# A two-layer gated transformer block: data laid out by partition, and the last combination moved into the expert loop's phase

### What does this kernel compute?

```python
x = x + tanh(g_xattn[0]) * attention0(layernorm(x), ctx)     # 16 heads, causal, keys and values from ctx
x = x + tanh(g_ffn[0])   * experts0(layernorm(x))            # 16 experts; each takes its 64 best tokens of every batch
x = x + tanh(g_xattn[1]) * attention1(layernorm(x), ctx)     # 16 heads, masked, output projection
x = x + tanh(g_ffn[1])   * experts1(layernorm(x))            # 32 experts; each token takes its 4 best; plus a shared expert

# experts1, the part that ends the kernel
topk_w, topk_idx = top_k(softmax(x @ router_w), 4);  topk_w /= sum(topk_w)
act = silu(x @ w_gate[e]) * (x @ w_up[e])
routed = sum over the 4 chosen e of topk_w * (act @ w_down[e])
```

### What was edited?

Three things change.

1. **Layout.** Inputs, weights and DRAM rows are arranged so that one partition's share of a transfer is contiguous. x comes as [s, b, d]: a load of four batches is one piece of 4 KB a partition. The context comes as [p, b, k, s]: 4 KB in layer 0, 1 KB in layer 1. All weights come by partition (`by_partition`), 2 or 4 KB a partition; keys and values of layer 0 come as one weight. Rows of `x_dram` and `xn_dram` are numbered s * 16 + b, so that a partition's 16 batches are 16 KB in a row; rows of `ys_dram` are numbered (s * 16 + b) * 4 + k. The number lists follow (`first`, `rows`, `value`, `clipped`): the same instructions with other constants, one addition on DVE becomes a multiply-and-add.
2. **The last combination moves into `experts1_phase`'s block.** The wait for the scatters goes from POOL to SP, which then loads pairs of batches (1 MB, 8 KB a partition) through four buffers.
3. **Odd batches are summed on TensorE.** DVE keeps the even batch of each pair (four dependent weighted additions). For the odd batch ACT spreads the four weights on diagonals (`spread`), TensorE adds X times the identity and four diagonal matmuls in one bank, ACT copies the bank back to `X` and issues the store; SP issues the stores of the even batches.

```diff
-                sp.dma_start(r.X[:, part, :], a["x"][part, :, :].rearrange("b s d -> s b d")).then_inc(x_in[n], 16)
+                sp.dma_start(r.X[:, part, :], a["x"][:, part, :]).then_inc(x_in[n], 16)
...
-                for k in range(KD):
-                    sp.dma_start(cT[:, part, k, :], a["ctx_t"][part, k * 128:(k + 1) * 128, :].rearrange("b p s -> p b s")
-                                 ).then_inc(c_in[n], 16)
+                sp.dma_start(cT[:, part, :, :], a["ctx_p"][:, part, :, :]).then_inc(c_in[n], 16)
...
-            sp.dma_start(x_dram.rearrange("(b s) d -> s b d", s=S), r.X[:, :, :]).then_inc(stored, 16)
+            sp.dma_start(x_dram.rearrange("(s b) d -> s b d", b=B), r.X[:, :, :]).then_inc(stored, 16)
...
-                    src = a[name][bass.ds(e, 1), :, :].rearrange("o (k p) n -> p (o k) n", p=128)
-                    sp.dma_start(t[:, :].rearrange("p (k n) -> p k n", n=src.shape[2]), src).then_inc(w_in, 16)
+                    sp.dma_start(t[:, :], a[name][bass.ds(e, 1), :, :].rearrange("o p n -> p (o n)")).then_inc(w_in, 16)
...
-            sp.dma_start(r.X[:, :, :], x_dram.rearrange("(b s) d -> s b d", s=S)).then_inc(back, 16)
+            sp.dma_start(r.X[:, :, :], x_dram.rearrange("(s b) d -> s b d", b=B)).then_inc(back, 16)
...
-            iota(value[:, :, :], [[B * S, TOPK], [S, B]], 1, 1)
+            iota(value[:, :, :], [[1, TOPK], [TOPK, B]], TOPK * B, 1)
...
+            for v in range(NXT):
+                sp.wait_ge(y_out[v], 16 * len(range(v, PAIRS, NXT)))
+            rows = ys_dram.rearrange("(s n u k) d -> s n (u k d)", n=B // 2, u=2, k=TOPK)
+
+            def load_pair(n):
+                sp.dma_start(picked[n % NY][:, :, :, :].rearrange("p u k d -> p (u k d)"), rows[:, n, :]).then_inc(p_in[n % NY], 16)
+
+            for n in range(NY):
+                load_pair(n)
+            for n in range(B // 2):
+                sp.wait_ge(even_sb, n + 1)
+                if n + NY < B // 2:
+                    sp.wait_ge(odd_ps, n + 1)
+                    load_pair(n + NY)
+                sp.dma_start(out[2 * n, :, :], r.X[:, 2 * n, :]).then_inc(even_out, 16)
...
-            for v in range(NXT):
-                pool.wait_ge(y_out[v], 16 * len(range(v, PAIRS, NXT)))
...
+            for n in range(B // 2):
+                pe.wait_ge(p_in[n % NY], (n // NY + 1) * 16)
+                pe.wait_ge(diag_sb, n + 1)
+                if n >= 2:
+                    pe.wait_ge(odd_sb, n - 1)
+                nc.tensor.matmul(XT[n % 2][:, 0:D], r.ident[:, :], r.X[:, 2 * n + 1, :], start=True, stop=False)
+                for k in range(TOPK):
+                    last = nc.tensor.matmul(XT[n % 2][:, 0:D], diag[n % 2][:, k, :], picked[n % NY][:, 1, k, :],
+                                            start=False, stop=k == TOPK - 1)
+                last.then_inc(odd_ps, 1)
...
+            for n in range(B // 2):
+                act.wait_ge(odd_ps, n + 1)
+                nc.scalar.copy(r.X[:, 2 * n + 1, :], XT[n % 2][:, 0:D]).then_inc(odd_sb, 1)
+                if n + 2 < B // 2:
+                    spread(n + 2)
+                act.wait_ge(odd_sb, n + 1)
+                act.dma_start(out[2 * n + 1, :, :], r.X[:, 2 * n + 1, :]).then_inc(odd_out, 16)
...
+                for k in range(TOPK):
+                    last = nc.vector.scalar_tensor_tensor(
+                        out=r.X[:, 2 * n, :], in0=picked[n % NY][:, 0, k, :], scalar=w4[:, 2 * n, k:k + 1],
+                        in1=r.X[:, 2 * n, :], op0=ALU.mult, op1=ALU.add)
+                    if k < TOPK - 1:
+                        ch.link(last)
+                last.then_inc(even_sb, 1)
```

More of the change, by code:

```diff
@@ L400, in _ @@
             dve.wait_ge(zeroed, 10)
[L401 removed]
+            dve.wait_ge(w_in, 16 * 5)
             ch.link(nc.vector.tensor_scalar(bq[:, :], bq[:, :], DH ** 0.5, None, ALU.mult))
@@ L902, in _ @@
                     pool.wait_ge(made, h)
-                nc.gpsimd.iota(first[h * CAP:(h + 1) * CAP, :, :], pattern=[[S, HB], [0, E0]], base=h * HB * S,
+                nc.gpsimd.iota(first[h * CAP:(h + 1) * CAP, :, :], pattern=[[1, HB], [0, E0]], base=h * HB,
                                channel_multiplier=0, allow_small_or_imprecise_dtypes=True).then_inc(made, 1)
@@ L1019, in _ @@
             dve.wait_ge(turned_ps, 1)
-            nc.vector.tensor_tensor(rows[:, :, :].rearrange("p e j -> p j e"),
-                                    TURNED[0][:, 0:128].rearrange("p (j e) -> p j e", e=E0), first[:, :, :], ALU.add)
+            nc.vector.scalar_tensor_tensor(out=rows[:, :, :].rearrange("p e j -> p j e"),
+                                           in0=TURNED[0][:, 0:128].rearrange("p (j e) -> p j e", e=E0), scalar=float(B),
+                                           in1=first[:, :, :], op0=ALU.mult, op1=ALU.add)
             dve.wait_ge(turned_ps, 2)
@@ L1648, in _, with experts1_phase @@
             added(3)
-def experts1_phase(nc, r, a, tile_expert, tile_rows, tile_dest, xn_dram, ys_dram, wgu, wgu_in, xt, x_in):
+def experts1_phase(nc, r, a, w4, tile_expert, tile_rows, tile_dest, xn_dram, ys_dram, wgu, wgu_in, xt, x_in, out):
     NBUF = 3
@@ L1676, in experts1_phase @@
             "xt_ps", "xt_sb", "wt0_sb", "wt1_sb", "gu_ps", "sg_sb", "hid_sb", "ht_ps", "ht_sb", "y_ps", "y_sb"))
+        NY = 4
+        picked = [sb(f"picked{n}", [128, 2, TOPK, D]) for n in range(NY)]
+        diag = [sb(f"diag{n}", [128, TOPK, 128]) for n in range(2)]
+        p_in = [sem(f"p_in{n}") for n in range(NY)]
+        even_sb, diag_sb, odd_ps, odd_sb, chain = (sem(n) for n in ("even_sb", "diag_sb", "odd_ps", "odd_sb", "dve_chain"))
+        even_out, odd_out = sem("even_out"), sem("odd_out")
         XT, GU, HT, Y = r.banks[0:2], r.banks[2:4], r.banks[4:6], r.banks[6:8]
@@ L1810, in _, with spread @@
                     take_weights(t + NBUF + 1)
+            def spread(n):
+                if n >= 2:
+                    act.wait_ge(odd_ps, n - 1)
+                for k in range(TOPK):
+                    last = nc.scalar.activation(diag[n % 2][:, k, :], r.ident[:, :], ACT.Copy, scale=w4[:, 2 * n + 1, k:k + 1])
+                last.then_inc(diag_sb, 1)
+            spread(0)
+            spread(1)
+            for n in range(B // 2):
[5 more added lines that the diff above has]
+                act.dma_start(out[2 * n + 1, :, :], r.X[:, 2 * n + 1, :]).then_inc(odd_out, 16)
+            act.wait_ge(odd_out, 16 * B // 2)
         @block.vector
@@ L1856, in _ @@
                     take_weights(t + NBUF + 1)
[L1859 to L1883 removed]
             ch = Chain(dve, chain)
[L1885 to L1887 removed]
+            for n in range(B // 2):
+                dve.wait_ge(p_in[n % NY], (n // NY + 1) * 16)
                 for k in range(TOPK):
[L1889 to L1894 removed]
+                    last = nc.vector.scalar_tensor_tensor(
+                        out=r.X[:, 2 * n, :], in0=picked[n % NY][:, 0, k, :], scalar=w4[:, 2 * n, k:k + 1],
+                        in1=r.X[:, 2 * n, :], op0=ALU.mult, op1=ALU.add)
                     if k < TOPK - 1:
                         ch.link(last)
[L1898 to L1903 removed]
+                last.then_inc(even_sb, 1)
 def build(nc, a, out):
```

95 lines of the change are left out of this document (33 added, 62 removed).

### What did one profiled run look like?

How to read it: one execution, slowest core, us unless ns; L and a number is a source line. 1 busy time by engine, 2 the same in 40 slices (tenths; PEclk the granted TensorE clock), 3 DMA queues, 4 the chain that set the end, 5 groups by cost and what they waited for, 6 DMA issues and landing times. The chain is left out here.

```text
span 1438.6 us, 26031 instructions
## 1 busy us (share of the span) xinstructions
PE 1263.1 (88%) x8922; PEld 941.3 (65%) x8922; DVE 758.4 (53%) x1612; ACT 657.8 (46%) x1458; POOL 666.3 (46%) x631
## 2 busy tenths in 40 slices
PE   4999861999999999999999549999799999999970
PEld 2565541888888888888888437777656755555530
DVE  4777635444444444444444145666475245555547
ACT  2776731554554555554554216566231145555530
POOL 4222004366666666666664332221027837777750
PEclk9999965999999999999999869999689999999995
DMA  6333343344444444444443445400300047777758
GB/s 172 47 55 56 53 135 132 76 105 106 103 105 103 105 106 104 104 105 106 105 104 40 88 136 174 148 19 2 104 1 0 22 129 224 227 226 222 219 145 292
DMA packets 179027, 161.91 MB, mean 113 GB/s; under 512 B 79461, under 2 KB 141931, under 8 KB 178928
## 3 DMA queue, kind: packets, MB, share of 16 engines
q1 hardware_dynamic: 143504, 105.45, 25.8%
q0 software_dynamic: 32256, 52.46, 17.9%
q10 hardware_dynamic: 3168, 2.76, 0.6%
HBM read 122.86 MB, written 39.85 MB: 113 GB/s over the span
## 5 line engine op out<-in xcount | busy, mean ns | idle before, releaser
L1092 POOL DMA_INDIRECT x_dram<-e_y,rows x128 | 218.2, 1705 | 199.8 <-ACT e_y L1196 175.1
L1084 POOL DMA_INDIRECT e_xtok<-xn_dram,rows x128 | 125.8, 983 | 74.5 <-issue 38.4
L1125 PE MATMUL bank<-e_xg_hi,e_w_hi 128*128 128x512 f32 x512 | 158.9, 392 | 0.0
L1125 PE MATMUL bank<-e_xg_hi,e_w_lo 128*128 128x512 f32 x512 | 158.3, 390 | 0.0
L1125 PE MATMUL bank<-e_xg_lo,e_w_hi 128*128 128x512 f32 x512 | 158.1, 390 | 0.0
L1230 DVE TENSOR_TENSOR e_hid<-e_sg,bank 128x512 f32<-128x512 f32 x128 | 88.0, 688 | 126.2 <-PE bank L1125 92.2
L1186 ACT CAST e_hidden_hi<-e_hid 128x512 fp32r<-128x512 f32 x128 | 79.5, 621 | 160.9 <-DVE e_hid L1230 160.9
L1233 DVE TENSOR_TENSOR e_hidden_lo<-e_hid,e_hidden_hi 128x512 fp32r<-128x512 f32 x128 | 88.6, 692 | 87.9 <-ACT e_hidden_hi L1186 87.9
L1736 PE MATMUL bank<-e_wt,e_xT 128*64 128x384 f32 x640 | 118.5, 490 | 1.7 <-DVE e_wt L1818 1.7
L1710 POOL DMA_INDIRECT ys_dram<-e_yt,tile_dest x80 | 86.7, 1083 | 53.3 <-issue 33.2
L1125 PEld LDWEIGHTS bank<-e_xg_hi,e_w_lo 128*128 128x128 f32 x512 | 96.7, 189 | 20.3
(11 more groups left out here) (270 smaller groups left out, 2445.5 us busy)
## 6 DMA issues: line engine op xcount, KB each, us to landing
e_wd<-in_L_down SPq DMA_DIRECT2D x160, 192.0 KB
e_w<-in_L_ffn_w SPq DMA_DIRECT2D x48, 512.0 KB
wgu<-in_L_gate_up SPq DMA_DIRECT2D x8, 1536.0 KB, 7.4
c_y<-ys_dram SPq DMA_DIRECT2D x16, 512.0 KB, 7.9
X<-in_x SPq DMA_DIRECT2D x4, 512.0 KB, 8.0
b_cT<-in_ctx_t SPq DMA_DIRECT2D x8, 256.0 KB, 5.9
v_dram<-b_vtok SPq DMA_DIRECT2D x16, 128.0 KB, 1.8
b_vs<-v_dram SPq DMA_DIRECT2D x16, 128.0 KB, 3.5
```

What stands on the lines that cost most here:

```text
L1084: nc.gpsimd.indirect_dma_start(out=xtok[q][:, :], out_offset=None, in_=xn_dram[:, :], in_offset=bass.IndirectOffsetOnAxis(ap=rows[:, e, q: ...
L1092: nc.gpsimd.indirect_dma_start(out=x_dram[:, :], out_offset=bass.IndirectOffsetOnAxis(ap=rows[:, e, q:q + 1], axis=0), in_=y[q][:, :], in_ ...
L1125: last = nc.tensor.matmul(bank[f % 2][:, :], w[:, k * F0 + f * 128:k * F0 + (f + 1) * 128], x[:, k, h * SLOTS:(h + 1) * SLOTS], start=(w, ...
```

### How long did it take before?

| | |
|---|---|
| median of 3 runs (lowest to highest) | 1431.31 us (1429.56 to 1437.14) |
| the profiled execution's own time | 1440.32 us |
| its span, first to last instruction | 1438.6 us |
| TensorE busy | 1263.1 us (88%) |
| DVE, ACT, POOL busy | 758.4, 657.8, 666.3 us |
| moved by DMA | 161.91 MB, 113 GB/s over the span |

### What did the forecast say?

TensorE was taken to bound the experts and tiles, DVE the last combination; layout counts only where engines idle for loads. End 8.6 + start 1.0 + x_dram 0.6 + layer 1's loads 0.8 = 11.0 us: 1420 us, range 1412 to 1428.

### Did it help?

The edit saved 0.62% of the run time.

The changed kernel takes 1420.62 us in the median (1413.63 to 1426.93, 10 runs), the kernel before 1429.3 (1425.56 to 1437.14, 10 runs): a ratio of 0.9938, with a 95% interval of 0.9912 to 0.9965. That is 8.7 us less, 0.62%, with an interval that reaches from 0.35 to 0.88%, and the median lies within a microsecond of the 1420 that were forecast. The profiled execution has a span of 1424.7 us (before 1438.6).

What follows compares the result with a forecast made beforehand.

Steps and rivals of the forecast that it cites:

- The drain: At the end, SP waits for the scatters itself, POOL's drain beside the loads: 4.6 us less, minus any longer combination.
- The combination: Last combination: DMA becomes the bound, loads at 398 GB/s; with the drain the end gives 8.6 us (10.3 at 430).
- the buffers don't starve DMA: Last combination: the fifth load flows from 1409.0, the first four keep DMA busy until 1410.1, a margin of 1.1 us.
- Rival D: Last combination: flow through four buffers stutters, each gap costs 2.6 us; two gaps leave 5.8 us, 1425.5 us; chance 0.06.
- The start: x's first loads in 4 KB pieces let DVE's statistics finish sooner: 1.0 us, bounds 0 and 3.7.
- x_dram back: Load of x_dram after layer 0's experts, at 398 instead of 365 GB/s: 0.6 us of 8.2 (0 to 1.2).
- Layer 1's first loads: Start of layer 1's attention, loads up to wo in larger pieces: 0.8 us saved (0 to 3).
- Costed at nothing: Layer 0's expert weights, hidden by full TensorE; first expert's gathers, under 0.7 us either way; other loads beside other work.
- The 9 us: Profiled execution of before, 1440.32 us, stood 9 us over the median of 1431.31; no stage known to hold them.
- A: Whole kernel: piece size buys nothing, the end gives 6.6 us at 363 GB/s, the rest 0: 1424.7 us; chance 0.15.
- B: Last combination: TensorE stays at half clock, eight pairs at 4.5 us; about 1432 us, no change; chance 0.06.
- C: Combination loads: the new 64 KB pitch slows DRAM; at 200 GB/s the flow takes 47.9 us, 1444 us; chance 0.07.

Runs made afterwards that it cites:

- e3: Changed kernel with its new combination in a block of its own behind POOL's wait, drain and the barrier; 1421.41 us, ratio 0.9936.
- e4: Changed kernel with all 64 additions of the last combination on DVE, none on TensorE; 1420.95 us, ratio 0.9944.
- e2: Kernel before with the combination moved and odd batches on TensorE, but no layout changed (1 KB pieces); 1424.57 us, ratio 0.9969.
- e6: Changed kernel with eight buffers for pairs of batches instead of four; 1416.45 us, ratio 0.9905.
- e10: Kernel before with only x and layer 0's expert weights in the new layout, 4 KB pieces; 1426.32 us, one run.
- e8: Changed kernel with unused identity products on TensorE ahead of layer 1's attention (14) and routing (12); 1414.92 us, ratio 0.9882.
- e1: Changed kernel with every layout new but the last combination as before, all additions on DVE; 1428.95 us, ratio 0.9997.
- e5: Changed kernel once more, unedited; 1416.84 us, ratio 0.9893.

### Why was the prediction right, point by point?

*The drain*: 4.6 us forecast, 4.7 measured from scatter to first load, 3.8 at the end when it is put back (e3).

*The combination*: of the end's 8.6 us, 7.7 came in the profiles of before and after. DVE's halved work (e4: 2.5 us) and the 8 KB pieces (e2: 2.0) carry it beside the drain. Two errors nearly cancel. The first loads ran at 428 to 434 GB/s, not 398. But the step "the buffers don't starve DMA" failed, though DMA was not idle. The fifth load was issued 9.7 us behind the first, as worked out (9.45), while the four before it were through sooner; from 1403 to 1408 DMA's share was 0.99, but it moved only 334 GB/s, and the fifth load was seen 7.6 us behind its issue. The last pair came 28.0 us behind the first load instead of 26.8; e6 shows 24.2 without the buffers' limit. (One of the prediction's sums is off by little: at 430 GB/s for the loads the end gives 10.2 us, not 10.3.) Rival D, "stutters", was thus in part true; its price here was 2.7 us, not two gaps of 2.6.

*The start*: taken at 1.0, measured 2.3, through x's pieces as argued (e10). DVE's statistics now follow each other nearly without a gap, which is close to the 2.9 us that stood as DVE's bound. The value should have been nearer that bound.

*x_dram back*: taken at 0.6. Four profiles with the old layout (e10 is one of them) have 8.64 to 8.89 us from the issue to DVE, 8.7 in the mean, the nine with the new one 8.05 to 8.94, 8.5 in the mean: 0.2 at best.

*Layer 1's first loads*: TensorE's product does come about 1 us sooner behind `wo`, but the attention as a whole takes 191.9 to 194.5 us in seven profiles with the new layout and 192.4 to 194.7 in four without it, 193.1 in the mean of either. Where it is long, products at half clock eat the microsecond: in after TensorE stays at 0.50 up to 848 us. That is no effect of the layout, for e10, whose loads there are the old ones, has it too and the longest attention of all:

```profile
843.00:847.00 4.00, 2.89 (x11) 1.24 (x14) 1.44 (x3) 0.00 (x0) 0.00 (x0) 0.50 0.54 124
```

e8 shows the clock's part: its attention is 4 to 5 us shorter than in the two profiles of the changed kernel.

*Costed at nothing*: the experts' loop stayed at 567 to 568.4 us in every profile. The first expert's gathers, put at under 0.7 us either way, move between 12.8 and 15.9 us, but by chance and with either layout (below).

*The 9 us* of before's profile above the median, which I could put in no stage: it had the long gathers, 2.5 us over its second profile, and the long routing, 9.4 us over that of e10 and of the lower groups. That before's own median has the short routing is argued from there; no profile of it shows that. Both are in no kernel's favour, but they make single medians move by several us.

*The rivals.* A falls with e1, e2 and e10. B falls: TensorE was at 1.00 from the third window on. C falls: at a pitch of 64 KB the first pairs moved at 428 to 434 GB/s, faster than any row. *How near.* Put together from stages, 2.3 + 0.2 + 0 + 7.7 = 10.2 us against 11.0 forecast; the two measurements of the kernel gave 8.7 and 12.9 of their medians, 1429.3 - 1420.62 and 1429.74 - 1416.84. The mechanism and the size of the sum hold; that the first median meets the 1420 to under a microsecond is luck. Five of those ten runs lie in the upper group, and of before's ten only one, 1437.14, does clearly. The lowest times of the two differ by 11.9 us (1425.56 - 1413.63), the highest by 10.2 (1437.14 - 1426.93).

### What carries over to other kernels?

Look for gains at places where an engine stands idle until a load lands, and there piece size can count well beyond 512 B, though not at each (x at the start gained 2.3 us, the return of `x_dram` 0.2 at best); behind a busy TensorE, as in layer 0's experts, it counted for nothing. When a wait in front of TensorE gets shorter, check the granted clock behind it: products that start sooner at half clock may end no sooner. Before a median is believed, sort the runs: two groups 9 us apart moved one kernel's ratio between 0.9938 and 0.9893, while that kernel's start and end repeated within 0.1 us. Gathers, attention and routing did not; they have to be set apart first.

### What did the runs show of the hardware that was not expected?

*Gathers beside DVE.* POOL's issue of a gather takes 0.95 us, but up to 1.97 when it begins while DVE subtracts one tile in SBUF from another, three times, for 3.5 us. The timeline of before, the seventh and eighth gather and DVE's subtractions:

```profile
240.12 1.88 POOL L1084 DMA_INDIRECT e_xtok<-xn_dram,rows  x1 [0.30 <-issue]
242.30 1.97 POOL L1084 DMA_INDIRECT e_xtok<-xn_dram,rows  x1 [0.30 <-issue]
...
239.95 3.50 DVE L1212 TENSOR_TENSOR e_w_lo<-e_w,e_w_hi 128x1024 fp32r<-128x1024 f32 x3 [8.63 <-ACT e_w_hi L1170]
```

In before the seventh and eighth gather both fall behind DVE's start; in after the seventh, at 237.13, starts just ahead of DVE's 237.40, and the long one is the ninth. In all thirteen profiles the gathers' stage is 12.8 to 13.5 us when the seventh gather starts ahead of DVE and 14.9 to 15.9 when behind it. And the first gather that starts behind DVE, by 0.1 to 1.1 us, ends in each of the thirteen 2.04 to 2.05 us behind DVE's start (240.12 + 1.88 - 239.95 above), however early it started: as if it waited for the end of the first of the three subtractions. The Trainium skill, GPSIMD Engine Reference, section 1. Specifications, says that GPSIMD shares its SBUF interfaces with VectorE and contends with its two-input instructions; the trace agrees, 0.95 against 1.97 us.

*TensorE busy at half clock.* In the long routing TensorE is busy without a pause from 1027 to 1046 us and stays at 0.50; in the short one (e5) the same products run at 1.00 within some 6 us of the first.

*Loads in line and stores.* With loads in 8 KB pieces alone DMA moved 428 to 434 GB/s in after; once loads waited for buffers and the outputs' 1 KB rows went along, 315 to 423. ACT's stores alone are not the reason: with all loads in line (e6) it was still 417 and 429 beside them.
